# Last tokens placed ahead of a step's rows, combination batches of 1, 2, 4 and 7, a cubic root beside row work, expert totals on VectorE

### What does this kernel compute?

```python
x = x + gnn(layernorm(x), ...)             # x: 6250 x 256
x = x + ffn(layernorm(x)[None], ...)[0]
# gnn: 106250 edges, 8 relations made of 4 bases
W = einsum('rb,bio->rio', w_comp, weight);  Hr = einsum('ni,rio->nro', feat, W)
agg = segment_sum(Hr[src, etypes] * norm, dst)
gnn = relu(agg + feat @ loop_weight + h_bias)
# ffn: 16 experts, the best 2 of each token
gate_logits = x @ gate_w + gate_b
topk_vals, topk_idx = top_k(gate_logits, 2);  topk_w = softmax(topk_vals)
h = relu(einsum('bsh,ehf->bsef', x, w1) + b1)          # 256 -> 512
expert_out = einsum('bsef,efh->bseh', h, w2) + b2      # 512 -> 256
y = x + sum(topk_w[..., None] * sel, axis=2)           # sel: the chosen two
ffn = (y - mean(y)) / sqrt(var(y) + 1e-5) * gamma + beta
```

### Which lines change?

In the turn after the last tile, the bias addition of the step there comes after `place` and not before it. The store count moves ahead of the next weight load in SyncE's queue. TensorE no longer multiplies the running total of the experts' tokens; VectorE adds each tile's counts to a total of its own and folds it into the shift and the limit. The batches of the combination have 1, 2, 4 and six times 7 tiles. The rows are scaled by -1.5 gamma between the small operations of the root, which is one cubic and one Newton step where there were three Newton steps.

```diff
--- before.py
+++ after.py
@@ -79,7 +79,9 @@
 BANK = 512
 E_BUFS = 20
 E_TILES = 7
-GUESS = 0x5F3759DF - (1 << 22) - (1 << 31)
+E_SIZES = [1, 2, 4, 7, 7, 7, 7, 7, 7]
+assert sum(E_SIZES) == TILES
+GUESS = 0x5F3759DF - (1 << 22)
 
 
 MIXED_STEPS = 2 * (TILES + 2 - MIX_FROM)
...
@@ -548,12 +553,11 @@
                                      ).then_inc(w2_loaded[s % RING], 16)
                     sp.dma_start(disp_d[bass.ds(row_of(s - RING), P), :], yo[s % RING][:, :]
                                  ).then_inc(yo_stored[s % RING], 16)
+                    note_stored(s - RING - STORED_BEHIND)
                 if s + 2 < STEPS:
                     sp.wait_ge(hT_ready, s)
                     sp.dma_start(w1_s[(s + 2) % RING], w1_cat[bass.ds(expert_of(s + 2), P), :]
                                  ).then_inc(w1_loaded[(s + 2) % RING], 16)
-                if s >= MIXED_STEPS:
-                    note_stored(s - RING - STORED_BEHIND)
 
             for n in range(SEEN_STORED + STEPS + RING - MIXED_STEPS, STEPS):
                 note_stored(n)
...
@@ -1125,10 +1129,10 @@
                 rank = finish_p[:, RANK_AT:RANK_AT + EXPERTS]
                 count = finish_p[:, COUNT_AT:COUNT_AT + EXPERTS]
                 dve.wait_ge(rank_done, t + 1)
-                v.tensor_copy(cnt_i[:, :], count)
-                v.tensor_tensor(slf[:, :], rank, shift[:, :], ALU.add)
-                v.tensor_tensor(beyond[:, :], rank, limit[:, :], ALU.is_ge)
-                v.tensor_tensor(seen[:, :], seen[:, :], both[:, :], ALU.add)
+                v.tensor_tensor(cnt_i[:, :], count, cnt[:, :], ALU.add)
+                v.tensor_tensor(cnt[:, :], count, cnt[:, :], ALU.add)
+                v.tensor_tensor(slf[:, :], rank, shift_c[:, :], ALU.add)
+                v.tensor_tensor(beyond[:, :], rank, limit_c[:, :], ALU.is_ge)
                 dve.drain()
                 v.tensor_scalar(full_i[:, :], cnt_i[:, :], P.bit_length() - 1, None, ALU.arith_shift_right)
                 dve.drain()
@@ -1142,6 +1146,7 @@
                 v.tensor_copy(full_old[:, :], full[:, :])
                 dve.drain()
                 v.tensor_scalar(page_new[:, :], cum[:, :], done[:, :], float(EXPERTS - 1), ALU.add, ALU.add)
+                v.tensor_tensor(limit_c[:, :], limit[:, :], cnt[:, :], ALU.subtract)
                 dve.drain()
                 v.tensor_tensor(page_gap[:, :], page_new[:, :], page[:, :], ALU.subtract)
                 v.scalar_tensor_tensor(here[:, :], page_new[:, :], part_new[:, :], cross[:, :], ALU.is_equal, ALU.mult)
@@ -1160,6 +1165,7 @@
                 v.scalar_tensor_tensor(page[:, :], shift[:, :], 1.0 / P, full[:, :], ALU.mult, ALU.add)
                 v.tensor_tensor(q[:, :], q[:, :], add_q[:, :], ALU.add)
                 dve.drain()
+                v.tensor_tensor(shift_c[:, :], shift[:, :], cnt[:, :], ALU.add)
                 v.tensor_tensor(slx[:, :, :], oh[:, :, :], slf[:, :].unsqueeze(1).to_broadcast([P, 2, EXPERTS]),
                                 ALU.mult)
                 dve.drain()
@@ -1186,7 +1192,7 @@
                 def over(a, dim):
                     return a[0:1, :].unsqueeze(dim).to_broadcast([1, EXPERTS, EXPERTS])
 
-                v.scalar_tensor_tensor(empty[:, :], full[:, :], float(P), finish_p[:, COUNT_AT:COUNT_AT + EXPERTS],
+                v.scalar_tensor_tensor(empty[:, :], full[:, :], float(P), cnt[:, :],
                                        ALU.mult, ALU.is_equal)
                 dve.drain()
                 v.scalar_tensor_tensor(age[:, :], empty[:, :], EMPTY, page[:, :], ALU.mult, ALU.add)
@@ -1239,6 +1245,8 @@
                     dve.drain()
                 if t >= 2:
                     place(t - 2, counted)
+                if t == TILES + 1:
+                    add_b2(a - 3)
                 if t < TILES:
                     for p in range(4):
                         hots(t, p)
@@ -1260,7 +1268,7 @@
                 if t < TILES:
                     for p in range(6, 8):
                         hots(t, p)
-                if b is not None and b >= 2:
+                if b is not None and b >= 2 and t != TILES:
                     add_b2(b - 2)
                 if t < TILES:
                     rest_hots(t)
@@ -1333,35 +1341,48 @@
                     v.bn_aggr(mv_e[:, j, :], st_e[:, j, :])
                 dve.drain()
 
-            def root_of(tiles):
+            def emit(tiles):
+
+
 
                 n, a = len(tiles), tiles[0]
                 h, i, y, u = var_half[:, 0:n], guess_i[:, 0:n], root[:, 0:n], root_a[:, 0:n]
+                rows_left = list(enumerate(tiles))
+
+                def rows_scaled(m):
+                    for j, t in rows_left[0:m]:
+                        v.scalar_tensor_tensor(y_e[t % E_BUFS][0], y_e[t % E_BUFS][0], mv_e[:, j, 0:1], gam15[:, :],
+                                               ALU.subtract, ALU.mult)
+                    del rows_left[0:m]
+                    dve.drain()
+
                 v.scalar_tensor_tensor(h, mv_e[:, 0:n, 1], 0.5, eps_half[:, a:a + n], ALU.mult, ALU.add)
-                dve.drain()
+                rows_scaled(1)
                 v.tensor_scalar(i, h.bitcast(I32), 1, None, ALU.arith_shift_right)
-                dve.drain()
+                rows_scaled(1)
                 v.tensor_scalar(y.bitcast(I32), i, -1.0, float(GUESS), ALU.mult, ALU.add)
-                dve.drain()
-                for _ in range(3):
-                    v.tensor_tensor(u, y, y, ALU.mult)
-                    dve.drain()
-                    v.tensor_tensor(u, u, h, ALU.mult)
-                    dve.drain()
-                    v.scalar_tensor_tensor(y, u, -1.5, y, ALU.add, ALU.mult)
-                    dve.drain()
-
-            def emit(tiles):
-                for j, t in enumerate(tiles):
-                    v.scalar_tensor_tensor(y_e[t % E_BUFS][0], y_e[t % E_BUFS][0], mv_e[:, j, 0:1], gam[:, :],
-                                           ALU.subtract, ALU.mult)
-                root_of(tiles)
+                rows_scaled(1)
+                v.tensor_tensor(u, y, y, ALU.mult)
+                rows_scaled(1)
+                v.tensor_tensor(u, u, h, ALU.mult)
+                rows_scaled(1)
+                v.scalar_tensor_tensor(u, u, -5.0 / 3, u, ALU.add, ALU.mult)
+                rows_scaled(1)
+                v.scalar_tensor_tensor(y, u, 1.25, y, ALU.add, ALU.mult)
+                rows_scaled(n)
+                v.tensor_tensor(u, y, y, ALU.mult)
+                dve.drain()
+                v.scalar_tensor_tensor(u, u, 2.25, h, ALU.mult, ALU.mult)
+                dve.drain()
+                v.scalar_tensor_tensor(y, u, -1.5, y, ALU.add, ALU.mult)
+                dve.drain()
                 for j, t in enumerate(tiles):
                     v.scalar_tensor_tensor(res[t], y_e[t % E_BUFS][0], root[:, j:j + 1], res[t], ALU.mult, ALU.add
                                            ).then_inc(o_ready, 1)
 
-            for a in range(0, TILES, E_TILES):
-                tiles = range(a, min(a + E_TILES, TILES))
+            v.tensor_scalar(gam15[:, :], gam, -1.5, None, ALU.mult)
+            for m, n in enumerate(E_SIZES):
+                tiles = range(sum(E_SIZES[:m]), sum(E_SIZES[:m]) + n)
                 mix(tiles)
                 emit(tiles)
 
@@ -1507,8 +1528,7 @@
             def rank(t):
                 pe.wait_ge(both_ready, t + 1)
                 for at, earlier in ((RANK_AT, before), (COUNT_AT, ones)):
-                    mm(finish_p[:, at:at + EXPERTS], ones[:, :], seen[:, :], start=True, stop=False)
-                    last = mm(finish_p[:, at:at + EXPERTS], earlier[:, :], both[:, :], start=False, stop=True)
+                    last = mm(finish_p[:, at:at + EXPERTS], earlier[:, :], both[:, :], start=True, stop=True)
                 last.then_inc(rank_done, 1)
 
             def queue_turn(t, n):
```

More of the change, by code:

```diff
@@ L236, in build @@
         both = sb("both", [P, EXPERTS])
-        seen = sb("seen", [P, EXPERTS])
         slf = sb("slf", [P, EXPERTS])
@@ L242, in build @@
         gap = sb("gap", [P, TILES])
+        cnt = sb("cnt", [P, EXPERTS])
+        shift_c = sb("shift_c", [P, EXPERTS])
+        limit_c = sb("limit_c", [P, EXPERTS])
         cnt_i = sb("cnt_i", [P, EXPERTS], I32)
@@ L288, in build @@
         root_a = sb("root_a", [P, E_TILES])
+        gam15 = x_c[0]
         ends_q = sb("ends_q", [1, EXPERTS, TILES])
@@ L582, in _ @@
                                          (rel[:, :], [4, QUADS], 0, 0), (part_new[:, :], [1, 1], EXPERTS, 1), (page[:, :], [1, EXPERTS], 0, 0),
-                                         (shift[:, :], [P, EXPERTS], 0, 0)):
+                                         (shift[:, :], [P, EXPERTS], 0, 0), (shift_c[:, :], [P, EXPERTS], 0, 0)):
                 g.iota(to, pattern=[step], base=base, channel_multiplier=mult, allow_small_or_imprecise_dtypes=True)
@@ L842, in _ @@
             v.memset(eps[:, :], EPS)
-            v.memset(seen[:, :], 0.0)
```

(26 more changed lines are left out.)

### What does the profiler show before the change?

One profiled execution on the slowest core, in us unless ns is written; L12 is line 12 of the kernel. 1 busy time (PEld: TensorE's weight loads), 2 busy tenths in 40 slices (PEclk: granted clock), 3 DMA queues, 4 the chain that ended last, 5 costly groups with the idle time before them and its releaser, 6 DMA issues.

```text
span 1512.5 us, 32865 instructions
## 1 busy us (share of the span) xinstructions
PE 1280.3 (85%) x8459; PEld 1170.2 (77%) x8459; DVE 848.4 (56%) x3847; ACT 299.2 (20%) x877; POOL 1031.7 (68%) x1069
## 2 busy tenths in 40 slices
PE   2578787878799999989899989999899998899991
PEld 2467686767688888988888988888888887788880
DVE  7715566454545555555555555655545463407998
ACT  3411100000011111212111111211111111343330
POOL 2477777777777777777777777777777772027770
PEclk9677988778699999999999999999999999999995
DMA  9554443443567777777777777777777775799995
GB/s 388 200 146 119 126 124 111 129 125 116 169 220 248 244 242 238 240 233 240 238 242 248 235 240 244 241 228 248 231 238 233 229 236 160 268 365 399 393 361 191
DMA packets 167680, 345.16 MB, mean 228 GB/s; under 512 B 41145, under 2 KB 103618, under 8 KB 167106
## 3 DMA queue, kind: packets, MB, share of 16 engines
q0 software_dynamic: 49728, 135.86, 29.3%
q10 hardware_dynamic: 50544, 121.05, 23.7%
q1 hardware_dynamic: 67218, 86.07, 16.4%
HBM read 286.88 MB, written 55.55 MB: 226 GB/s over the span
## 4 chain that ended last, share of the span: by engine, by line
PE 43%; DVE 16%; issue 12%; POOL 12%; DMA 7%; DVEq 6%; SPq 2%; ACT 1%; POOLq 1%; ACTq 0%
PE bank L1445 13%; POOL rows_all L607 10%; PE bank L1490 10%; PE bank L1534 7%; PE bank L1548 7%; PE bank L1487 3%; DVEq L424 3%; DMA rows_r<-xn_d,idx_r 2%; DMA disp_d<-yo 2%; PE bank L1375 2%; DMA hT_all<-weight_in 1%; DVE xnT_all L1360 1%; DVE hot_all L1046 1%; PE bank L1503 1%; POOL disp_d L627 1%
## 5 line engine op out<-in xcount | busy, mean ns | idle before, releaser
L607 POOL DMA_INDIRECT rows_all<-xn_d,idx_h x784 | 758.4, 967 | 252.3 <-issue 246.2
L1445 PE MATMUL bank<-hot_all,rows_all 128*128 128x128 f32 x3136 | 403.5, 284 | 28.3 <-DMA rows_all<-xn_d,idx_h 27.8
L1445 PEld LDWEIGHTS bank<-hot_all,rows_all 128*128 128x128 f32 x3136 | 380.2, 197 | 37.8 <-issue 21.2
L1534 PE MATMUL bank<-xdT,w_all 128*128 128x128 f32 x1808 | 230.1, 283 | 0.0
L1046 DVE SCALAR_TENSOR_TENSOR hot_all<-iota_n,dw_h 128x128 f32<-128x128 f32 x784 | 219.0, 346 | 10.5 <-PE bank L1445 4.8
L1534 PEld LDWEIGHTS bank<-xdT,w_all 128*128 128x128 f32 x1808 | 221.6, 200 | 0.1
L1548 PE MATMUL bank<-w_all,hT_all 128*128 128x256 f32 x904 | 217.0, 383 | 0.0
L1490 PE MATMUL bank<-const_s,zts 128*128 128x256 f32 x784 | 190.6, 399 | 0.0
L1548 PEld LDWEIGHTS bank<-w_all,hT_all 128*128 128x128 f32 x904 | 163.0, 190 | 27.7 <-issue 10.3
L1490 PEld LDWEIGHTS bank<-const_s,zts 128*128 128x128 f32 x784 | 160.3, 205 | 25.5
L776 ACT ACTIVATE hT_all<-bank,w_all 128x128 f32<-128x128 f32 x452 | 128.9, 368 | 185.6 <-PE bank L1534 151.8
(11 more groups left out here) (238 smaller groups left out, 1370.1 us busy)
## 6 DMA issues: line engine op xcount, KB each, us to landing
w_all<-w_in ACTq DMA_DIRECT2D x74, 640.0 KB
w_all<-w_in ACTq DMA_DIRECT2D x74, 514.0 KB
w_all<-w_in SPq DMA_DIRECT2D x39, 514.0 KB
w_all<-w_in SPq DMA_DIRECT2D x31, 512.0 KB
rows_all<-xn_d,idx_h POOLq DMA_INDIRECT x784
disp_d<-zeros SPq DMA_DIRECT2D x47, 256.0 KB, 9.9
xd<-disp_d ACTq DMA_DIRECT2D x74, 128.0 KB
disp_d<-yo ACTq DMA_DIRECT2D x71, 128.0 KB
```

What stands on the lines that cost most here:

```text
L607: g.indirect_dma_start(out=rows[k], out_offset=None, in_=xn_d, in_offset=bass.IndirectOffsetOnAxis(ap=idx_h[t % IDX_RING][:, k:k + 1], axi ...
L1445: last = mm(windowed(h, at), rows_[:, h * P:(h + 1) * P], hot_.rearrange("p (b n) -> p b n", b=BASES), start=start, stop=stop, skip_group_ ...
L1534: last = mm(h_p[s % 2][:, f * P:(f + 1) * P], w1_s[s % RING][:, k * FF + f * P:k * FF + (f + 1) * P], xdT[s % RING][:, k, :], start=(k == ...
```

### How fast was the old version?

| what | before |
|---|---|
| median of 3 runs (lowest, highest) | 1512.95 us (1512.81, 1514.64) |
| the profiled execution's own time, and its span | 1514.32 us, 1512.5 us |
| busy share: TensorE, VectorE, ScalarE, GpSimd | 85%, 56%, 20%, 68% |
| row gathers L607: count, busy, idle before them | 784, 758.4 us, 252.3 us (246.2 of it issue) |
| mean granted TensorE clock | 0.928 |

### What did the forecast say?

GpSimd's gather queue was taken to set the pace until about 1,250 us, with 0 gained there, and VectorE from 1368.8 us to the end. Gains of 4 + 2.8 + 4 = 10.8 us gave 1502 us, range 1495 to 1507.

### Did it help?

The kernel now needs 0.54% less time.

| what | before | after |
|---|---|---|
| median of 4 runs (lowest, highest) | 1513.24 us (1512.81, 1514.64) | 1504.97 us (1503.57, 1507.88) |
| ratio to before, 95% interval | | 0.9946 (0.9929 to 0.9963) |
| the profiled execution's own time, and its span | 1514.32 us, 1512.5 us | 1507.88 us, 1506.1 us |
| row gathers: busy, idle before them | 758.4 us, 252.3 us | 755.4 us, 253.1 us (249.0 of it issue) |

The change is 8.3 us faster. The profiled execution after is the slowest of four, so absolute times of its trace run late. This zero leaves out that the last rank product itself is 0.9 us shorter (1.05 instead of 1.9 us).

A forecast was written before the change was run, and what follows sets the result against it.

The forecast's parts named there:

- VectorE paces the end, and scaling rows between the root's small operations hides nothing: From 1368.8 us VectorE combines tiles back to back; interleaving gains almost nothing, and 5.99 us become some 5.2 us.
- little overlap: In each combination batch, together with two fewer small operations at about 0.24 us, it brings 5.99 to some 5.2 us.
- Five batches at 0.8 us less, 4 us: In the combination, the five batches that follow the fourth each take 0.8 us less, 4 us together.
- The fourth batch 2.8 us earlier: In the combination, held up by tile 13 landing near 1388 us, it ends near 1404.6 instead of 1407.35 us.
- The whole combination starts 4 us earlier: Some 6.6 us go ahead of the last scatter; 4 us are credited to the unmixed steps' start and first return gather.
- The early store notes: In SyncE's queue, notes ahead of the weight loads might hold those loads back by the rest of a 5 to 6 us store.
- worst case: TensorE starves behind held-back weight loads, and 6 us of small batches come on top, about 1518 us; slower had chance 0.02.

### Why was the prediction right, and which steps missed?

The forecast was 1502 us, between 1495 and 1507, as a sum of 4, 2.8 and 4 us. The kernel took 1504.97 us, from 1513.24, ratio 0.9946 (0.9929 to 0.9963). Other kernels are compared by their ratio to the kernel before, which ran again beside them.

The main cause is the combination at the end. From the first return gather to the last row VectorE needed 161.4 us before and 155.5 us with the change, 5.9 us less, and a kernel that had of the change only the combination and the expert totals took 1507.53 us, ratio 0.9947 (0.9928 to 0.9966), where the whole change has 0.9946. Its first return gather came as long after the start of the last rank product as in the kernel before (68.0 us in both), and its VectorE then needed 155.4 us.

- **VectorE paces the end, and scaling rows between the root's small operations hides nothing.** This held. Rows and root of seven tiles took 5.99 us before and 5.21 us with the change; 5.2 was forecast. A small operation and a row operation cost 0.64 us as a pair, as they do apart (0.24 and 0.40). The "little overlap" that the forecast added is not there: of the 0.78 us, two operations fewer are some 0.5, and 0.24 come from the operation that forms the root's starting value, 0.17 instead of 0.41 us. The Trainium skill, VectorE: DVE Perf Modes, section "Rules for kernel authors", has it that in a chain of VectorE operations their number is what to cut; this trace agrees, with 0.24 us for each small one with its drain.
- **Five batches at 0.8 us less, 4 us.** Mis-sized: the period fell from 20.17 to 19.57 us, 0.6 us, so five batches gave 3.0 us. The 0.8 us came from one batch of the kernel before in which the starting value took 0.41 us. That was so in the first four of its seven batches; in the last three it took 0.17 us, as in every full batch of the change. Of the five batches, the two with 0.41 us became 0.78 us shorter and the three others 0.47 to 0.48. Why that operation took either time is open: only kernels with the old root and its old constant show 0.41 us, and the two were not tried apart. With the old root put back into the change the period was 20.17 us again, and the rows took 3.9 us longer.
- **The fourth batch 2.8 us earlier.** Right as a sum: counted from the first return gather, its sums begin 54.8 us after it (1400.91 less 1346.13) instead of 57.7, 3.0 us earlier. But the split into 1, 2 and 4 is the small part of it: with seven batches of seven they begin 55.7 us after the gather, so the first two batches of seven gave 2.1 us (two roots 0.78 us shorter are 1.6 of it) and the split 0.9. The fourteenth tile (number 13) landed 40.6 us after the first return gather, and in batches of seven VectorE reached it at 41.5 us; that is all a split can win there.
- **The whole combination starts 4 us earlier.** Nearly the size, 3.6 us. The forecast counted two rank products of 0.43 us each among what is saved, so the count begins here at the start of the last rank product. The last slots were written 6.3 us sooner (5.9 us after it instead of 12.2), the first unmixed step began 4.7 us sooner (17.4 instead of 22.1), the first return gather 3.6 us sooner (64.4 instead of 68.0). The step that failed is that what reaches the first unmixed step reaches the return gathers as well: 1.1 us was lost between them, as much as TensorE's pauses ahead of that gather. With the store notes alone put back behind the weight loads, the step came 5.1 us sooner than before and the gather 5.3.
- **The early store notes.** The forecast put them into its worst case, with TensorE starving and a time near 1518 us, and gave them nothing in the sum. They do cost: SyncE waited 38.7 us for stores instead of 14.5, TensorE's steps lost 2.1 us in pauses, and with the notes alone put back the pauses were gone, the first return gather came 1.7 us sooner and the kernel took 1499.56 us, ratio 0.9906 (0.9890 to 0.9921). Early notes alone, in the kernel before, delayed that gather by 1.6 us (67.7 instead of 66.1, from the end of the last rank product), while the time, 1515.26 us at a ratio of 1.0012 (0.9998 to 1.0026), stayed undecided. From the first unmixed step to the first return gather it was 45.7 to 46.8 us in three traces with late notes and 47.0 to 49.1 us in five with early ones. The direction is plain, the size is not: three kernels that are the same up to that gather differ by 1.3 us in it. Nor do late notes rule such waits out: with the notes and the bias addition both put back, SyncE still waited 32.1 us for stores. So what was forecast as 4 us for the start is 5.3 with late notes and 3.6 with early ones.

Together the traces give 3.6 + 5.9 = 9.5 us from the start of the last rank product on; the medians gave 8.3, with an interval from 5.6 to 10.7. Nothing has to come from the tile loop: the row gathers there were busy 755.4 us, before 758.4, with 249.0 us of issue between them, before 246.2.

Open: putting the store notes back behind the weight loads gained 6 us by the ratios, and the two traces differ by only 1.6 us behind the last rank product. Ahead of it they differ by 6.7 us, where the two kernels run the same code. There, three kernels that are the same up to that point took 24.9, 29.9 and 30.8 us from the start of the last row gather to the start of the last rank product, so single traces scatter by 6 us in that stretch alone; whether the medians' difference is such scatter isn't settled. With early notes, putting the bias addition back ahead of the last placement moved the median by nothing that can be measured (0.9944 instead of 0.9946), with late ones it cost 6 us by the ratios (0.9906 to 0.9947) and 5.3 us in the traces. The expert totals were not tried by themselves; the 0.9 us by which the last rank product is shorter is what the traces show of them.

### What carries over to other kernels?

Where an engine works back to back to the end, cut its operations; putting short ones between long ones on the same engine won nothing here, as each still takes its turn. Before a price is read from one batch, look at the others: here an operation in it took 0.41 us in some and 0.17 in others. Before a batch is split so that it can start early, look up when its later inputs land: here that left 1 us to win. A wait in a queue that also issues loads belongs behind the loads that the next steps need, even where what it reports seems urgent: here the early wait put pauses of about 2 us into the steps, and by the ratios the change was faster without it.

### What was not expected of the hardware?

A 128 KB store took 4.9 to 7.6 us to land in the chain of waits of the kernel with the bias addition put back, while the DMA engines were busy nearly all the time (their share was 0.95 there from 1340 to 1380 us, and in the change 0.96 to 1.03 from 1304 to 1440 us). Where one took 7.63 us, the queue that waited for it served a step only every 5.4 us. The Trainium skill, DMA: Bandwidth & Descriptors, section "Anatomy of one DMA — SWDGE (gpsimd) path", fits 2.0 us plus bytes at 436 GB/s, for transfers that GpSimd issues. Carried over to a store that SyncE issues, it gives an estimate of 2.3 us; the measured time decides here. The same section says that a DMA's wait is held by the queue that issues it and not by the DMA engines; SyncE's 38.7 us of waits with loads behind them agree.

The end of the tile loop moved by 7.8 us between single executions of kernels whose loops differ little, nearly as much as the whole change is worth: a place in the program, here the last rank product, was a far steadier zero than the start of the span.
